# Another order of work in a fused attention and low-rank stage, and an earlier load of the next stage's first entry

### What is the reference?

```python
# layer 2, 16 heads of width 16, 64 keys for each of two batches
attn = softmax(einsum('bqhd,bkhd->bhqk', x_norm @ Wq.T, K) * SCALE)
x = x + tanh(g_xattn[2]) * (einsum('bhqk,bkhd->bqhd', attn, V) @ Wo.T)
# layer 2, feed-forward of rank 64
H = gelu((norm(x) @ U1) @ V1 + b1)
x = x + tanh(g_ffn[2]) * ((H @ U2) @ V2 + b2)
# layer 3, causal self-attention, 16 heads of width 32, 1024 tokens a batch
a = softmax(einsum('bshd,bthd->bhst', q, k) * D ** -0.5) * mask
```

### What does the change do?

In the fused stage each round's list is put in another order on TensorE and ScalarE: the norm of pair j-3 is turned and copied first, the probabilities are transposed and copied in two halves ahead of the exponentials, the second low-rank product runs one round earlier (round offset 4, not 5) and the low-rank output behind it at offset 5, in the round after. VectorE scales the bias in round 2, not before round 0. A one-element exponential stands at the end of four rounds on ScalarE. In layer 3 the first entry's quarters 0 and 1 are loaded after pair 3, quarter 2 after pair 4, quarter 3 and the values after pair 5; the values have a semaphore of their own, on which only the output product waits.

```diff
-    TURN, FIRST, HIDDEN, SECOND, ADD = 3, 3, 4, 5, 6
+    TURN, FIRST, HIDDEN, SECOND, LOW, ADD = 3, 3, 4, 4, 5, 6
...
 # GpSimd
-                pool.wait_ge(bias_made, 1)
                 for j in range(PAIRS + ADD):
+                    if j == TURN:
+                        pool.wait_ge(bias_made, 1)
...
 # TensorE, queries(j)
+                    if j >= 4:
+                        pe.wait_ge(norm_stored, j - 3)
...
-                def turn(j):
+                def turn(j, h):
...
-                    for n in range(4 * j, 4 * j + 4):
-                        if n % 2 == 0:
-                            pe.wait_ge(exped, n // 2 + 1)
+                    pe.wait_ge(exped, 2 * j + h + 1)
+                    for n in range(4 * j + 2 * h, 4 * j + 2 * h + 2):
...
 # TensorE, first_rank(m)
+                    pe.wait_ge(probs_stored, 4 * min(m + FIRST, PAIRS))
...
 # TensorE, round j
                         scores(j)
+                    if TURN <= j < PAIRS + TURN:
+                        pe.wait_ge(q_stored, min(j + 1, PAIRS))
+                        pe.wait_ge(sums_read, min(j - 1, PAIRS))
+                        norm_turn(pe, j - TURN, tiles_of(core["xn"]))
+                    if 1 <= j <= PAIRS:
+                        turn(j - 1, 0)
                     if j + 1 < PAIRS:
                         pe.wait_ge(q_stored, j + 1)
                         queries(j + 1)
+                    if 1 <= j <= PAIRS:
+                        turn(j - 1, 1)
                     if 2 <= j <= PAIRS + 1:
                         output(j - 2)
-                    if 1 <= j <= PAIRS:
-                        turn(j - 1)
+                    if FIRST <= j < PAIRS + FIRST:
+                        first_rank(j - FIRST)
                     if HIDDEN <= j < PAIRS + HIDDEN:
                         hidden(j - HIDDEN, 0)
-                    if TURN <= j < PAIRS + TURN:
-                        pe.wait_ge(q_stored, min(j + 2, PAIRS))
-                        pe.wait_ge(sums_read, min(j - 1, PAIRS))
-                        norm_turn(pe, j - TURN, tiles_of(core["xn"]))
                     if 1 <= j <= PAIRS:
                         pe.wait_ge(q_stored, min(j + 2, PAIRS))
+                        if j > TURN:
+                            pe.wait_ge(norm_stored, j - TURN + 1)
                         values(j - 1)
                     if HIDDEN <= j < PAIRS + HIDDEN:
                         hidden(j - HIDDEN, 1)
-                    if FIRST <= j < PAIRS + FIRST:
-                        first_rank(j - FIRST)
+                    if LOW <= j < PAIRS + LOW:
+                        low_output(j - LOW)
                     if SECOND <= j < PAIRS + SECOND:
                         second_rank(j - SECOND)
-                        low_output(j - SECOND)
...
 # ScalarE, round j (store_probs(j, h) copies two of the four banks of a pair)
+                    if TURN <= j < PAIRS + TURN:
+                        norm_store(act, j - TURN, [(core["xt"], None, None)])
+                    if 1 <= j <= PAIRS:
+                        store_probs(j - 1, 0)
                     if j + 1 < PAIRS:
                         store_queries(j + 1)
+                    if 1 <= j <= PAIRS:
+                        store_probs(j - 1, 1)
                     if j < PAIRS:
                         exponentials(2 * j)
-                    (the four copies of probabilities stood here)
                         exponentials(2 * j + 1)
+                    if FIRST <= j < PAIRS + FIRST:
+                        store_p(j - FIRST)
                         gelus(j - HIDDEN, 0)
-                    (norm_store stood here)
                         gelus(j - HIDDEN, 1)
-                    (store_p stood here)
                         store_r(j - SECOND)
+                    if HIDDEN <= j < PAIRS - 1:
+                        nc.scalar.activation(warm[:, :], core["ident"][:, 0:1], ACT.Exp)
...
 # VectorE
-                dve.wait_ge(weights_in, weights_total)
-                nc.vector.tensor_scalar(b2[:, :], b2[:, :], gate2, None, ALU.mult).then_inc(bias_made, 1)
                 for j in range(PAIRS + ADD):
+                    if j == TURN - 1:
+                        dve.wait_ge(weights_in, weights_total)
+                        nc.vector.tensor_scalar(b2[:, :], b2[:, :], gate2, None, ALU.mult).then_inc(bias_made, 1)
...
-LOADS = 2 * 2 * 4 + 1
+LOADS = 2 * 2 * 4
...
-    sp.dma_start(values[:, p], ...).then_inc(loaded[p], 16)
+    sp.dma_start(values[:, p], ...).then_inc(values_in[p], 16)
...
-                    if k >= half - 1:
-                        load_entry(sp, scratch, entry, 0, 0, (k - half + 1,))
+                    if half - 1 <= k <= half + 1:
+                        load_entry(sp, scratch, entry, 0, 0, ((0, 1), (2,), (3,))[k - half + 1])
...
 # TensorE in the self-attention, output(w)
+                    if w % KC == 0:
+                        pe.wait_ge(values_in[e % 2], 16 * (e // 2 + 1))
```

More of the change, by code:

```diff
@@ L2287, in stage_narrow_and_low_rank @@
         pt = sb("pt", [P, 2, 4, 512])
-        inverse, heads = sb("inverse", [P, 512]), sb("heads", [P, 2, 2, DC, P])
+        inverse, heads, warm = sb("inverse", [P, 512]), sb("heads", [P, 2, 2, DC, P]), sb("warm", [P, 1])
         low_sem, clear_low = named_semaphores(nc, "l2f")
@@ L2350, in scores @@
                     last.then_inc(scores_ready, 1)
-                def turn(j):
-                    if j >= HIDDEN - 1:
+                def turn(j, h):
+                    if h == 0 and j >= FIRST:
                         pe.wait_ge(p_stored, j - FIRST + 1)
-                    if j >= SECOND:
+                    if h == 0 and j >= SECOND:
                         pe.wait_ge(r_stored, j - SECOND + 1)
-                        pe.wait_ge(low_added, j - SECOND + 1)
-                    for n in range(4 * j, 4 * j + 4):
-                        if n % 2 == 0:
-                            pe.wait_ge(exped, n // 2 + 1)
+                    if h == 0 and j >= LOW:
+                        pe.wait_ge(low_added, j - LOW + 1)
+                    pe.wait_ge(exped, 2 * j + h + 1)
+                    for n in range(4 * j + 2 * h, 4 * j + 2 * h + 2):
                         if n >= 2:
                             pe.wait_ge(probs_stored, n - 1)
-                        u, h = n // 2 % 2, n % 2
                         for m in range(4):
-                            g, c = (4 * h + m) // 2, m % 2
+                            g, c = (4 * (n % 2) + m) // 2, m % 2
                             last = nc.tensor.transpose(ps[:, 4 + n % 2, m * P:(m + 1) * P],
-                                                       ex[:, j % 2, u, g, c * P:(c + 1) * P], core["ident"][:, :])
+                                                       ex[:, j % 2, h, g, c * P:(c + 1) * P], core["ident"][:, :])
                         last.then_inc(probs_turned, 1)
@@ L2373, in values @@
                         pe.wait_ge(out_added, j)
-                    if j >= 2:
-                        pe.wait_ge(norm_stored, j - 1)
                     for bank, weights in ((7, None), (6, v_blk)):
@@ L2433, in low_output @@
                     pe.wait_ge(r_stored, m + 1)
-                    pe.wait_ge(p_stored, min(m + SECOND - FIRST + 1, PAIRS))
+                    pe.wait_ge(p_stored, min(m + LOW - FIRST + 1, PAIRS))
                     if m >= 1:
@@ L2506, in store_r, with store_probs @@
                     copy_bank(nc, qr[:, m % 2, :], ps[:, 4, 0:PAIR]).then_inc(r_stored, 1)
+                def store_probs(j, h):
+                    for n in range(4 * j + 2 * h, 4 * j + 2 * h + 2):
+                        act.wait_ge(probs_turned, n + 1)
+                        if j >= 2:
+                            act.wait_ge(heads_ready, 2 * (j - 1))
+                        copy_bank(nc, pt[:, j % 2, n % 4, :], ps[:, 4 + n % 2, :]).then_inc(probs_stored, 1)
                 store_queries(0)
                 for j in range(PAIRS + ADD):
+                    if TURN <= j < PAIRS + TURN:
+                        norm_store(act, j - TURN, [(core["xt"], None, None)])
+                    if 1 <= j <= PAIRS:
+                        store_probs(j - 1, 0)
                     if j + 1 < PAIRS:
@@ L2513, in _ @@
                         store_queries(j + 1)
+                    if 1 <= j <= PAIRS:
+                        store_probs(j - 1, 1)
                     if j < PAIRS:
                         exponentials(2 * j)
[L2516 to L2522, removed]
                         exponentials(2 * j + 1)
+                    if FIRST <= j < PAIRS + FIRST:
+                        store_p(j - FIRST)
                     if HIDDEN <= j < PAIRS + HIDDEN:
                         gelus(j - HIDDEN, 0)
-                    if TURN <= j < PAIRS + TURN:
-                        norm_store(act, j - TURN, [(core["xt"], None, None)])
-                    if HIDDEN <= j < PAIRS + HIDDEN:
                         gelus(j - HIDDEN, 1)
```

(12 more changed lines are left out.)

### Where does the old version spend its time?

How to read it: one execution, slowest core, us unless ns; L and a number is a source line. 1 busy time by engine, 2 the same in 40 slices (tenths; PEclk the granted TensorE clock), 3 DMA queues, 4 the chain that set the end, 5 groups by cost and what they waited for, 6 DMA issues and landing times. The chain is left out here.

```text
span 2177.9 us, 34097 instructions
## 1 busy us (share of the span) xinstructions
PE 1943.2 (89%) x12515; PEld 1494.8 (69%) x12579; DVE 1183.7 (54%) x2344; ACT 926.2 (43%) x1887; POOL 545.6 (25%) x974
## 2 busy tenths in 40 slices
PE   6995996786789899999999799799898899999997
PEld 5663884565556566666666588555686688888897
DVE  4873223447666388888888534377343632323232
ACT  4221002324546588888888533233332432222232
POOL 2012222331124322222222333201132212221232
PEclk9997996599999999999999999899999999999999
DMA  3005442012004934444440300300000535564684
GB/s 101 1 1 167 149 146 54 29 25 28 1 1 129 280 89 98 98 98 98 98 98 12 113 21 1 73 1 1 16 1 3 173 136 176 163 185 154 195 285 159
DMA packets 169668, 198.94 MB, mean 91 GB/s; under 512 B 43627, under 2 KB 139906, under 8 KB 163360
## 3 DMA queue, kind: packets, MB, share of 16 engines
q1 hardware_dynamic: 157840, 183.67, 28.7%
q0 software_dynamic: 10944, 13.03, 3.2%
q10 hardware_dynamic: 720, 0.07, 0.0%
HBM read 162.45 MB, written 36.70 MB: 91 GB/s over the span
## 5 line engine op out<-in xcount | busy, mean ns | idle before, releaser
L3088 DVE TENSOR_REDUCE l3s_mx<-banks 128x1 f32<-128x1024 f32 x256 | 308.5, 1216 | 28.2 <-PE banks L2984 27.6
L1317 PE MATMUL banks<-l3f_xrt,l3f_w 128*128 128x256 f32 (+1 forms) x1536 | 275.5, 340 | 1.5 <-issue 1.5
L1317 PEld LDWEIGHTS banks<-l3f_xrt,l3f_w 128*128 128x128 f32 x1536 | 248.1, 191 | 26.9 <-issue 1.7
L2984 PE MATMUL banks<-l_stack 128*128 128x512 bf16 x960 | 249.2, 381 | 12.3 <-DMA l_values_in<-l_values 9.0
L1602 DVE TENSOR_SCALAR l3f_sg<-banks 128x256 f32<-128x256 f32 (+1 forms) x192 | 72.0, 375 | 280.3 <-PE banks L1317 280.3
L1384 ACT ACTIVATE l3f_sg<-l3f_sg 128x256 f32<-128x256 f32 (+1 forms) x192 | 72.3, 377 | 201.8 <-DVE l3f_sg L1602 201.8
L2984 PEld LDWEIGHTS banks<-l_stack 128*128 128x128 bf16 x1024 | 100.5, 98 | 77.1 <-DMA l_values_in<-l_values 9.4
L3079 ACT ACTIVATE x_features<-banks,l3s_mx 128x1024 f32<-128x1024 f32 x128 | 142.4, 1113 | 25.6 <-DVE l3s_mx L3088 23.8
L3079 ACT ACTIVATE xn_tokens<-banks,l3s_mx 128x1024 f32<-128x1024 f32 x128 | 142.4, 1113 | 25.0 <-DVE l3s_mx L3088 24.9
L1330 PE MATMUL banks<-l3f_w,l3f_ht 128*128 128x256 f32 x624 | 138.5, 379 | 0.0
L3000 PE MATMUL banks<-ident,xn_tokens 128*128 128x128 f32 x832 | 120.5, 277 | 18.0 <-DVE l_shared L3051 9.9
(11 more groups left out here) (546 smaller groups left out, 3594.2 us busy)
## 6 DMA issues: line engine op xcount, KB each, us to landing
l3f_w<-in_L_ffn_gate_up_w_dram SPq DMA_DIRECT2D x24, 2048.0 KB, 8.4
l3f_w<-in_L_ffn_down_w_dram SPq DMA_DIRECT2D x24, 1024.0 KB, 7.7
l0f_w<-in_L_ffn_W_dram SPq DMA_DIRECT2D x16, 1024.0 KB, 7.2
l_stack<-l_q_part SPq DMA_DIRECT2D x64, 256.0 KB, 5.7
l_stack<-l_k_part SPq DMA_DIRECT2D x64, 256.0 KB, 11.5
l_q_part<-l_stack SPq DMA_DIRECT2D x24, 256.0 KB, 3.6
l_k_part<-l_stack SPq DMA_DIRECT2D x24, 256.0 KB, 4.3
l_values<-l_shared SPq DMA_DIRECT2D x16, 256.0 KB, 4.5
```

The costliest lines, as they stand in the source:

```text
L1317: last = nc.tensor.matmul(ps[:, f % 4, h * PAIR:h * PAIR + size(t)], w1_sb[:, p, dc, h * FF + f * P:h * FF + (f + 1) * P], xrt[:, p, dc, 0 ...
L2984: last = nc.tensor.matmul(ps[:, 2 * (v % SCORES) + h, :], stack[p][0][s][:, r, si * P:(si + 1) * P], stack[p][1][s][:, r, h * 512:(h + 1) ...
L3088: nc.vector.tensor_reduce(mx[:, v % RING:v % RING + 1], ps[:, 2 * (v % SCORES):2 * (v % SCORES) + 2, :].rearrange("p a n -> p (a n)"), AX_ ...
```

### What were the times without the change?

| what | value |
|---|---|
| time, median of 3 runs | 2179.33 us (2178.38 to 2180.54) |
| profiled execution | 2179.62 us, span 2177.9 us |
| mean granted TensorE clock | 0.949 |
| TensorE matmul busy | 1943.2 us, 89% of the span |
| VectorE, ScalarE, GpSimd busy | 54%, 43%, 25% |
| TensorE busy in 505 to 520 us of the span | 10.70 of 15.00 us |
| TensorE busy in 551 to 566 us | 10.42 of 15.00 us |
| TensorE busy in 582 to 600 us | 13.51 of 18.00 us |
| TensorE busy in 665 to 740 us | 75.00 of 75.00 us |
| TensorE busy in 740 to 755 us | 6.66 of 15.00 us |

### What happened to the run time?

Run time went down by 0.97%.

The changed kernel takes 2159.06 us (median of 4 runs, 2157.46 to 2160.01) against 2179.93 us, a ratio of 0.9903 with a 95% interval of 0.9888 to 0.9918: 20.9 us less. The profiled execution has a span of 2157.7 us (before 2177.9), at a mean granted clock of 0.947 (before 0.949). TensorE is busy 1944.7 us (before 1943.2), so what went is waiting.

What follows compares the result with a forecast made beforehand. The prediction took in-order TensorE, the fused stage's busiest engine, as held up by waits for ScalarE copies. Terms 12 + 4 + 4 + 6 + 4 - 4.4, about 25 us saved, gave 2155 us, range 2143 to 2168.

Steps and rivals of the forecast that it cites:

- The value multiply waits 17.0 us for the copy of the norm: Fused stage, TensorE: turning and copying the norm first ends this wait behind four gelus; 12 of 17.0 us gained.
- what comes back: Fused stage, first two rounds: the norm turn at the head waits for its normalised input, about 2.2 us each, 4.4 lost.
- The other 5 us: Fused stage: part of the 17.0 us value-multiply wait, counted as returning as other waits, since VectorE's and ScalarE's work is unchanged.
- Copying probabilities ahead of the exponentials: Fused stage, ScalarE: earlier copies shorten the transposes' 7.6 us wait for a free bank; 4 us gained.
- The low-rank output a round later: Fused stage, TensorE: running it a pair later removes its 3.9 us wait for its operand's copy; 4 us counted.
- The bias later: Fused stage's start: moving VectorE's weights wait to the third round shortens the second scores' 6.8 us wait; 6 us gained.
- The earlier load: Before layer 3's scores: loading the entry's quarters earlier shortens the wait for values; at most 6.6 us, 4 taken.
- The rival way: Fused stage: TensorE waits at all eight norm turns, 38 us against 30 gained, near 2188 us; slower by over 0.2%: 0.06.

### Why the prediction came out as it did

The forecast was 2155 us, in a range of 2143 to 2168; the kernel took 2159.06 us, 20.9 us less than before where 25 were forecast. The sum came close, but some of its terms did not. The main cause of the gain is the order of ScalarE's copies that TensorE waits for. With the norm's turn and copy put back to their late place, and the first low-rank product behind them, the kernel took 2171.05 us, with the first exponential put back ahead of the copies of probabilities 2166.92 us, and with both 2181.70 us, the time of before (ratio 1.0011, interval 1.0001 to 1.0021), though every other part of the change stayed in.

- *The value multiply waits 17.0 us for the copy of the norm, queued behind gelus; 12 of them go.* Right in mechanism: the 17.0 us vanished, and putting the norm back brought 14.9 us of waiting back. Rounds 5 and 6, the full ones, went from 21.74 and 20.30 us to 15.34 us each, with TensorE busy nearly throughout. That it was too small shows in the net: the forecast took 4.4 us off for what comes back, 7.6 us in all, and putting the norm back cost 12.0 us, with what came back already taken off. The other 5 us were counted as coming back as other waits; five waits are new or longer by 6.2 us together, but the queries wait 0.6 us for the reciprocal where it was 3.7.
- *What comes back: 4.4 us in the first two rounds where the norm turn stands at the head.* Right in place, the waits low in size: it waited 3.0 and 3.2 us there for its normalised input. Beyond that the granted clock was 0.78 and 0.92 in these rounds, and eight transposes behind the wait took 1.92 us, not 1.04. The two rounds lost 2.4 us net. From the next round on there was no such wait, as argued. The Trainium skill, "TensorE: Matmul & The Clock Gate", section "Step-by-step: what each phase is for", has matmuls stay in program order, with only weight loads pulled ahead; this trace agrees, since the transposes behind the turn started at 531.12 us, though their exponentials had ended at 524.21 us.
- *Copying probabilities ahead of the exponentials is worth 4 us.* Too small: undone alone it cost 7.9 us. In the new order the copy of the queries stands behind the exponential too when it is put back, so this is the worth of that place in the new order, and not exactly what the change won over the old one.
- *The low-rank output a round later is worth 4 us.* Its wait for the copy of its operand fell from 3.9 to 0.5 us. It was not tried alone.
- *The bias later is worth 6 us.* This step failed. With the bias put first again the kernel took 2159.60 us, 0.5 us more, which is within the spread of the runs. Of the 6.8 us for which the second scores waited, 6 were never to be had: VectorE's maximum and centring of the first scores take some 5 us, and TensorE waits for them with the bias late as well, 3.2 us in four profiles. In these the first round fell from 9.85 to 6.34 or 6.35 us. In the changed kernel's own it fell to 7.26 us: the wait was 2.5 us, but its first scores took 2.09 us (before 1.17) and the queries behind them 2.76 us (before 1.99). At the stage's end the late bias was ahead by 1.7 us in that profile. The projection made that up: with the bias first its first sixteen products took 4.78 us, not 6.06, and the wait at its end was 5.57 us, not 6.08. Why the 3 us that the other profiles promise do not show in the time stays open.
- *The earlier load is worth 4 us.* This step failed as well: with the load put back the kernel took 2157.48 us, not more. The prediction saw that pair 5's sends fall behind the extra quarter, and took too little for it. The first copy of pair 7 may overwrite its buffer only when pair 5 has been sent; it came 84.6 us after the projection's start where it came 79.5 us before. It stood 5.8 us, which the changed kernel's profile puts down to a product that was done by then; the profiles of the four other runs with the new load name the send of the values for it (5.5 to 5.8 us), and with the old load no such copy stood over 1.1 us. So the barrier ended 3.3 us later, and of the 9 us wait 2.9 us were won at the first score. Behind it they were lost again: from the first score to the first expert product of the last stage the changed kernel took 997.2 us, three other profiles with the new load 996.5 to 996.7 and the fourth 994.0 us, the two with the old load 993.1 and 994.4 us. About 1 us of that is an output product in the attention that stood 0.8 us in the profile of the changed kernel, 1.1 us in the four others with the new load, and not at all in the two with the old. The profile shows nothing that it waited for, so the cause of this stop is open. So is the rest: other stretches of identical code differ by as much between profiles.

Summed by what the runs cost when undone singly, 12.0 + 7.9 + 0.5 - 1.6 is 18.8 us of 20.9; the last two can't be told from nothing. That the forecast's sum came close was in part luck: two steps that brought nothing in the times (10 us) stood against two that were taken too small (the norm 7.6 for 12.0, the copies 4 for 7.9). The rival way, a norm turn that waits in all eight rounds, needed the low-rank work of a round to be shorter than the reciprocal and the norm behind it; it happened in the first two rounds only. The later low-rank output, the second low-rank product a round earlier and the one-element exponentials were not tried alone; with the two orders undone they were worth nothing.

### What carries over to other kernels?

Where an in-order engine is nearly full, look for the places where it waits for a short copy, and ask what stands ahead of that copy on the other engine's list: here 0.6 us copies behind gelus and exponentials held TensorE for 25 us, and moving them first was worth the whole gain. Count a long single wait ahead of a barrier only up to the next thing that ends near it; the 9 us wait for loaded values hid a barrier that moved by 3 us when the transfers were put in another order. And a wait is worth only what its last releaser can give up: of 6.8 us behind late weights, 3.2 stayed as VectorE's own work.

### What did the runs show of the hardware?

An idle stretch of 3 us on TensorE cost more than itself: behind it eight transposes took 1.92 us against 1.04 us, in rounds whose granted clock was 0.78 and 0.92, not 1.00. ScalarE's change of function table took 1.28 us each time; the Trainium skill, "ScalarE: Activation LUTs", section "What ACT_TABLE_LOAD costs", has about 1283 ns for the load, and the trace agrees. Three sends of 256 KB took SyncE 6.05 us to issue (4.43 us for the same sends before), with the DMA engines filled by transfers in both, and SyncE issued its next transfer only then: the issue of a later transfer can be late as well as its data.
